# Filling 65-row matmul operands up to 128 rows in three stages of a fused transformer kernel

### What is the reference?

```python
h = h + _L0_attn_ref(_layernorm(h), ...)           # first attention
# expert stage: a router and six experts of three layers, 64 -> 64 -> 64 -> 64, the best two mixed
rh = relu(features @ router_w1 + router_b1)
h1 = relu(einsum('bsd,edh->bseh', features, expert_w1) + expert_b1)
h2 = relu(einsum('bseh,ehf->bsef', h1, expert_w2) + expert_b2)
expert_out = einsum('bsef,efo->bseo', h2, expert_w3) + expert_b3
# second attention: 8 heads of 64 channels
qkv = x @ Wqkv + bqkv
attn = softmax(einsum('bnqh,btqh->bnth', q, k) * d ** -0.5, axis=1)
av = einsum('bnnh,bnqh->bnqh', attn, v)            # only the diagonal of attn is used
out = av.reshape(b, n, d * h) @ W0 + b0
# last stage: hidden layer of 256, gate over 8 experts, one expert a token
H = gelu(xf @ W1 + b1); probs = softmax(H @ Wg + bg)
out = out + where(assign == e, probs[:, e:e + 1] * (H @ Wd[e] + bd[e]), 0)
```

### Which lines change?

Eight float32 operands get 128 rows instead of 65: `xT` of the expert stage and of the last stage, `xqkv`, the weights `rw1`, `ew1`, `w_qk` and `w1`, and `wv`, which is computed on the chip. The new rows of the activations are ones, those of the weights are zeros, so that no product changes its value. Shapes of results, the order of work and all column counts stay.

```diff
 phase_f:
-        xT = sb("xT", [C + 1, QA])
+        xT = sb("xT", [P, QA])
-                dve.memset(xT[C:C + 1, :], 1.0).then_inc(set_up, 1)
+                dve.memset(xT[C:P, :], 1.0).then_inc(set_up, 1)
 phase_c:
-                act.activation(wv[:].rearrange("c j h o -> c j (h o)"), pb[0:C + 1, 2:5, :], ACT.Copy).then_inc(wv_ready, 1)
+                act.activation(wv[0:C + 1].rearrange("c j h o -> c j (h o)"), pb[0:C + 1, 2:5, :], ACT.Copy).then_inc(wv_ready, 1)
 phase_d:
-        xT = sb("xT", [C + 1, RT * P])
+        xT = sb("xT", [P, RT * P])
-                pool.memset(xT[C:C + 1, :], 1.0).then_inc(set_up, 1)
+                pool.memset(xT[C:P, :], 1.0).then_inc(set_up, 1)
 build_program:
-        xqkv = keep("xqkv", [C + 1, XT * P])
+        xqkv = keep("xqkv", [P, XT * P])
-        wv, b0, bg = keep("wv_out", [C + 1, 3, H1, C]), ...
+        wv, b0, bg = keep("wv_out", [P, 3, H1, C]), ...
-        rest_of_l1 = ((xqkv[C:C + 1, :], 1.0), (ones[:], 1.0), ...)
+        rest_of_l1 = ((xqkv[C:P, :], 1.0), (wv[C:P], 0.0), (ones[:], 1.0), ...)
 LATER (the weights that are loaded during first attention):
-("rw1", C + 1, 32), ("ew1", C + 1, 3, P), ("w_qk", C + 1, H1, 3, P), ("w1", C + 1, 2, P)
+("rw1", P, 32), ("ew1", P, 3, P), ("w_qk", P, H1, 3, P), ("w1", P, 2, P)
 layout, on the host:
+    full_rows = lambda v: np.concatenate([v, np.zeros((P - v.shape[0],) + v.shape[1:], np.float32)], 0)
     (full_rows is put around rw1, ew1, w_qk and w1)
```

More of the change, by code:

```diff
@@ L2042, in build_program @@
         ones = keep("ones", [C, 1])
-        wv, b0, bg = keep("wv_out", [C + 1, 3, H1, C]), keep("b0", [P, C]), keep("bg", [E1, 1])
+        wv, b0, bg = keep("wv_out", [P, 3, H1, C]), keep("b0", [P, C]), keep("bg", [E1, 1])
         bd3, iota8 = ctx.enter_context(nc.sbuf_tensor("bd3", [3, E1 * C], BF16)), keep("iota8", [P, RT, E1])
-        rest_of_l1 = ((xqkv[C:C + 1, :], 1.0), (ones[:], 1.0), (nmx_all[:], 0.0), (es_all[:], 1.0), (diag_all[:], 0.0))
+        rest_of_l1 = ((xqkv[C:P, :], 1.0), (wv[C:P], 0.0), (ones[:], 1.0), (nmx_all[:], 0.0), (es_all[:], 1.0), (diag_all[:], 0.0))
         wvT, w0, bd = keep("wvT", [C, 3, H1, C + 1]), keep("w0", [C, H1, C]), keep("bd", [1, E1 * C])
@@ L2051, in build_program @@
     return nc
-LATER = (("wp", P, C + P), ("rw1", C + 1, 32), ("rw2", 33, E0), ("ew1", C + 1, 3, P), ("ew2", P, 3, P), ("eb2", P, 3),
-         ("ew3", P, 3, P), ("eb3", 1, 3 * P), ("iota", P, FT, E0), ("x_row_of", P, XT), ("w_qk", C + 1, H1, 3, P),
-         ("w1", C + 1, 2, P), ("wg", P, 2, E1), ("wd", P, 2, E1 * C))
+LATER = (("wp", P, C + P), ("rw1", P, 32), ("rw2", 33, E0), ("ew1", P, 3, P), ("ew2", P, 3, P), ("eb2", P, 3),
+         ("ew3", P, 3, P), ("eb3", 1, 3 * P), ("iota", P, FT, E0), ("x_row_of", P, XT), ("w_qk", P, H1, 3, P),
+         ("w1", P, 2, P), ("wg", P, 2, E1), ("wd", P, 2, E1 * C))
 INDICES = ("row_of", "k_row_of", "v_row_of", "x_row_of")
@@ L2179, in layout @@
     d["wp"] = wp.reshape(P, C + P)
-    d["rw1"] = with_bias(a["L0_ffn_router_w1"], a["L0_ffn_router_b1"])
+    d["rw1"] = full_rows(with_bias(a["L0_ffn_router_w1"], a["L0_ffn_router_b1"]))
     d["rw2"] = with_bias(a["L0_ffn_router_w2"], a["L0_ffn_router_b2"])
     w = a["L0_ffn_expert_w1"].reshape(3, 2, C, C).transpose(2, 0, 1, 3).reshape(C, 3, P)
-    d["ew1"] = np.concatenate([w, a["L0_ffn_expert_b1"].reshape(1, 3, P)], 0)
+    d["ew1"] = full_rows(np.concatenate([w, a["L0_ffn_expert_b1"].reshape(1, 3, P)], 0))
     for k, n in (("ew2", "L0_ffn_expert_w2"), ("ew3", "L0_ffn_expert_w3")):
@@ L2193, in layout @@
     w = np.concatenate([a["L1_attn_Wqkv"], a["L1_attn_bqkv"][None]], 0)
-    d["w_qk"] = np.tile(w.reshape(C + 1, 3, C, H1).transpose(0, 3, 1, 2), (1, 1, 1, 2))
+    d["w_qk"] = full_rows(np.tile(w.reshape(C + 1, 3, C, H1).transpose(0, 3, 1, 2), (1, 1, 1, 2)))
     d["wv1T"] = w.reshape(C + 1, 3, C, H1).transpose(2, 1, 3, 0)
@@ L2197, in layout @@
     d["b0"] = np.broadcast_to(a["L1_attn_b0"], (P, C))
-    d["w1"] = with_bias(a["L1_ffn_W1"], a["L1_ffn_b1"]).reshape(C + 1, 2, P)
+    d["w1"] = full_rows(with_bias(a["L1_ffn_W1"], a["L1_ffn_b1"])).reshape(P, 2, P)
     d["wg"] = a["L1_ffn_Wg"].reshape(2, P, E1).transpose(1, 0, 2)
```

### Where does the old version spend its time?

How to read it: one execution, slowest core, us unless ns; L and a number is a source line. 1 busy time by engine, 2 the same in 40 slices (tenths; PEclk the granted TensorE clock), 3 DMA queues, 4 the chain that set the end, 5 groups by cost and what they waited for, 6 DMA issues and landing times. The chain is left out here.

```text
span 1602.0 us, 33094 instructions; the slowest of 8 cores (1563.4 to 1602.0 us)
## 1 busy us (share of the span) xinstructions
PE 1437.0 (90%) x9919; PEld 856.0 (53%) x9919; DVE 1191.8 (74%) x2235; ACT 988.5 (62%) x1984; POOL 450.2 (28%) x466
## 2 busy tenths in 40 slices
PE   2999989568999999999998899579999999999968
PEld 2777756224434433333333554468888888886422
DVE  3677746557989999887756445259999999999634
ACT  3455556235656666777776334129999999999330
POOL 5778831350010000000000242434444444430202
PEclk9899979668999999999999688559999999999659
DMA  5000005991620000000000000000000000000000
GB/s 72 11 2 3 2 21 104 217 132 59 119 71 15 2 1 2 1 1 2 1 2 1 16 7 7 20 7 1 2 1 1 1 1 1 1 1 1 1 1 11
DMA packets 42479, 36.95 MB, mean 23 GB/s; under 512 B 33201, under 2 KB 37812, under 8 KB 42245
## 3 DMA queue, kind: packets, MB, share of 16 engines
q1 hardware_dynamic: 39382, 28.16, 9.4%
q0 software_dynamic: 2608, 6.67, 2.2%
q10 hardware_dynamic: 320, 0.00, 0.0%
HBM read 21.60 MB, written 13.22 MB: 22 GB/s over the span
## 5 line engine op out<-in xcount | busy, mean ns | idle before, releaser
L1012 DVE TENSOR_REDUCE t_mx<-t_ps 128x1 f32<-128x454 f32 (+1 forms) x721 | 416.5, 623 | 86.7 <-PE t_ps L812 72.5
L1136 ACT ACTIVATE rows<-t_ps 128x832 f32<-128x832 f32 (+7 forms) x550 | 334.9, 655 | 158.9 <-PE t_ps L831 155.9
L1620 DVE TENSOR_REDUCE nmx_all<-c_ps 128x1 f32<-128x912 f32 (+3 forms) x416 | 379.7, 974 | 30.3 <-PE c_ps L1539 29.1
L1708 ACT ACTIVATE c_ps<-c_ps,nmx_all 128x912 f32<-128x912 f32 (+3 forms) x416 | 372.1, 900 | 32.5 <-DVE nmx_all L1620 30.8
L1539 PE MATMUL c_ps<-c_stackq,c_stackk 128*128 128x456 f32 (+2 forms) x1456 | 359.5, 386 | 10.3 <-DVE c_stackk L1613 6.3
L1539 PEld LDWEIGHTS c_ps<-c_stackq,c_stackk 128*128 128x128 f32 (+1 forms) x1456 | 253.3, 188 | 82.2 <-issue 59.9
L812 PE MATMUL t_ps<-Ks,Qs 96*128 96x454 bf16 (+1 forms) x700 | 252.7, 374 | 24.4 <-DMA Qs<-q_parts 14.9
L831 PE MATMUL t_ps<-Qs,Ks 99*128 99x416 bf16 (+7 forms) x1100 | 230.0, 293 | 15.7 <-DVE Qs L1022 5.7
L843 PE MATMUL t_ps<-rows,V 128*17 128x416 f32 (+6 forms) x2200 | 193.9, 423 | 0.4 <-ACT rows L1136 0.3
L831 PEld LDWEIGHTS t_ps<-Qs,Ks 99*128 99x128 bf16 (+1 forms) x1100 | 98.5, 101 | 117.9 <-issue 72.7
L812 PEld LDWEIGHTS t_ps<-Ks,Qs 96*128 96x128 bf16 x700 | 65.5, 98 | 162.0 <-issue 146.0
(11 more groups left out here) (254 smaller groups left out, 1744.5 us busy)
## 6 DMA issues: line engine op xcount, KB each, us to landing
Ks<-k_parts SPq DMA_DIRECT2D x18, 396.0 KB, 24.2
k_parts<-XH SPq DMA_DIRECT2D x9, 288.0 KB
h_rows<-rows SPq DMA_DIRECT2D x2, 896.0 KB, 8.6
v_rows<-V SPq DMA_DIRECT2D x2, 850.0 KB, 46.0
h_rows<-rows SPq DMA_DIRECT2D x2, 768.0 KB
Qs<-q_parts SPq DMA_DIRECT2D x6, 208.0 KB, 7.6
XH<-in_x SPq DMA_DIRECT2D x3, 378.0 KB, 5.2
XH<-in_x SPq DMA_DIRECT2D x3, 351.0 KB, 13.8
```

What stands on the lines that cost most here:

```text
L1012: dve.tensor_reduce(mx[:, t % 2, h, k:k + 1], pb[:, 5 + n % RING, 0:min(KU, N - k * KU)], AX.X, ALU.max, negate=True).then_inc(mu_free, 1)
L1136: act.activation(prob[0:m, s % 2, 2 * pair:2 * pair + 2, 0:w], scored[:, :, 0:w], ACT.Exp).then_inc(p_full, 1)
L1620: dve.tensor_reduce(nmx_all[0:w, G, n:n + 1], block_of(w, n % UT), AX.XY if len(places(n % UT)) == 2 else AX.X, ALU.max, negate=True).then ...
L1708: act.activation(scores, scores, ACT.Exp, bias=nmx_all[0:w, G, n:n + 1], accum_out=es_all[0:w, G, n:n + 1]).then_inc(exp_done, 1)
```

### What were the times without the change?

| | |
|---|---|
| time, median of 3 runs | 1606.69 us (1605.56 to 1616.3) |
| time of the profiled execution | 1603.6 us |
| span of its slowest core | 1602.0 us |
| spans of the 8 cores | 1563.4 to 1602.0 us |
| mean granted TensorE clock, slowest core | 0.906 |
| PE busy | 1437.0 us (90%), 9919 instructions |
| DVE busy | 1191.8 us (74%) |
| ACT busy | 988.5 us (62%) |
| POOL busy | 450.2 us (28%) |

### What happened to the run time?

The kernel now needs 1.3% less time.

| | before | after |
|---|---|---|
| time, median (8 runs each) | 1609.62 us | 1589.52 us |
| ratio of after to before, 95% interval | | 0.987 (0.9846 to 0.9894) |
| time of the profiled execution | 1603.6 us | 1586.75 us |
| span of its slowest core | 1602.0 us | 1585.2 us |
| mean granted clock, core 0 | 0.906 | 0.929 |

The kernel is faster by 1.3%, about 20 us of the forecast 26. The two programs have the same matmuls in the same order; only rows differ, and one memset (of `wv`) is new.

The account below looks back on a forecast made before the run. TensorE, at 1.2 GHz on 65-row operands, was taken to bound the touched stages outside the steady attention scores. Gains of 10, 10, 4 and 2 us make 26: 1606.7 - 26 = about 1581 us, range 1560 to 1600.

Parts of the forecast that it names:

- the forecast 26: Whole kernel: total gain in us from values 10, expert stage 10, start of second attention 4 and last hidden layer 2.
- The clock rises for filled rows at equal busy time: TensorE, equally busy: 0.50 on 65 rows at 1510 to 1520 us, 1.00 on 128 rows at 1570 to 1580 us.
- The rival: Products at low clock: pauses before and between them cause it, filled rows do not raise it; 1606 us; within 1% 0.20.
- The filling costs almost nothing: All filled operands: no matmul gains a column, longer memsets keep their elements per lane, larger weight loads run far ahead.
- The values free 10 us: Value projections: 25.27 us of the chain shrink until VectorE sets the pace at 15.1 us, freeing 10 us.
- the 12.6 forecast: Value projections: TensorE needs 12.6 us instead of 25.27 at twice the clock.
- VectorE then sets the pace: 15.1 us: Value stretch: VectorE's 13 products of 0.69 us and 6 sums of 1.02 us make 15.1 us.
- The expert stage gives 10 us: Expert stage hidden layers: about 21 us lost to the low clock, half counted as gain, 10 us.
- TensorE's loss at 21 us: Expert stage: parts of 0.89 to 0.91 us, twice the full clock's need, over four groups of four tiles.
- The start of second attention gives 4 us: Start of second attention, 1040 to 1060 us: TensorE has 14.88 us in 20 at clock 0.50; 4 us counted.
- The last stage's hidden layer gives 2 us: Last stage: the hidden layer's filled rows give 2 us.

### Why was the prediction right on the cause and wrong in its terms?

The main cause, shown: the number of rows that the matmuls read. With the tiles, loads and memsets of 128 rows kept, but 65 rows read, TensorE needed 25.4 us for the value projections again, the stretch from their sums to the experts of the last stage took 41.2 us and the expert stage's matmuls 135.5 us, all as before the change; with 128 rows read they take 14.8, 35.6 and 126.8 us. The kernel went from 1609.62 to 1589.52 us.

- **The clock rises for filled rows at equal busy time.** Right for the stretch that it was read from. With 65 rows TensorE was busy 10.00 of 10 us at a granted 0.50 (1.2 GHz); with 128 rows the same projections were granted 0.73, then 0.95. The rival, that pauses make the low clock and filled rows do not raise it, falls here: the pause ahead of the projections was 2.92 us in both kernels, and TensorE did not stop until they were done. The Trainium skill, in "TensorE: Matmul & The Clock Gate", Part 1, "What's actually happening", says that the clock follows how busy the engine has been recently; here 25 us without a pause at 0.50 show that busy time alone does not raise it, and the measurement decides. As a rule for every product the step is too wide: in the second half of the last stage on core 0, with waits in between, the hidden layer took 2.77 and 2.90 us at 0.50 with 65 and with 128 rows alike.
- **The filling costs almost nothing.** Right. At an equal clock of 1.00, among the score units, six parts (matmul instructions of the profile) of a projection of 152 columns took 0.94 us with 65 rows and 0.94 us with 128. The Trainium skill, in "TensorE: Matmul & The Clock Gate", "Why this matters for your kernels", says that a single matmul over 32 rows takes the same time as one over 128; the trace agrees for 65, as long as the clock is equal. The memset of the expert stage's activations took 3.05 us for one row and for 64. The two projections, core 0 before and after:

```profile
1086.85 0.94 PE L1518 MATMUL c_ps<-xqkv,XH 65*128 65x152 f32 x6
```

```profile
1083.99 0.94 PE L1518 MATMUL c_ps<-xqkv,XH 128*128 128x152 f32 x6
```

- **The values free 10 us.** 6.5 us. TensorE came down to 14.8 us, near the 12.6 forecast, but the step "VectorE then sets the pace: 15.1 us" left out what VectorE does first in this stretch: the bias and the merge of the softmax sums, 7.25 us (1490.49 to 1497.74). The products and sums behind it took 13.4 us and the first sum into the results 0.6, so the stretch is 21.2 us long, not 15.1. With only the value projections filled it was 21.2 us too, on all eight cores.
- **The expert stage gives 10 us.** 5.9 us. Its matmuls did shrink by 8.4 us, but the step counted TensorE's time as the stage's. Once TensorE is at the upper level, GpSimd's three sums, 1.71 us a tile, pace the last tiles, and TensorE waits up to 14.8 instead of 10.7 us for the stage to end. With only this stage filled it showed the same: 124.8 us of matmuls, 139.6 us to the next stage, ratio 0.9926 (0.9876 to 0.9975). That TensorE's own share came near 10 us is partly luck. The step put TensorE's loss at 21 us and counted half of it. The 21 us took 0.89 to 0.91 us as the cost of a part, the mean length of instructions that overlap; the busy time in the same lines of the profile, 9.0 and 8.9 us for 12 parts, is 0.75 us a part. And the reason for halving, that half of the operands had 128 rows already, does not hold: on core 0 the parts of 512 columns of this second layer went from 19.1 to 12.8 us, those of the filled first layer from 18.5 to 16.7.
- **The start of second attention gives 4 us.** 2.0 us on cores 4 to 7, also when only these projections were filled, and less on cores 0 to 3 (46.0 to 45.3 us in the median). The step took TensorE as the limit there; once faster, it waits for other engines: on core 5 1.68 us for a gather, 0.83 and 0.80 us for VectorE's copies of the products, and 7.08 us for VectorE's splits ahead of the first score, against 6.31 before.
- **The last stage's hidden layer gives 2 us.** 4.8 us. The layer's own products did give about that, 0.9 to 2.5 us on the eight cores; the term left out the gate behind them. Unchanged, its first product ran at the clock that they left: 1.88 us on all cores, instead of 2.88 to 3.58. With only the hidden layer filled the stretch was 36.4 us instead of 40.4; with only the value projections filled it was 41.5.

The sum of terms was 26 us and is 20: three terms too large for engines that take over the pace, one too small for the clock's effect on neighbours. The errors cancel in part, so the time is nearer than the terms.

How rows act on the clock inside the chip is not shown, and counts between 65 and 128 were not tried. Nor is it shown what keeps some filled products at the lower level: on four cores the last 128-row products of the expert stage ran at it after the change, behind a pause of 1.75 us, and on core 2 they ran at the upper level behind the same pause. That a small neighbour runs at the level left behind is read from the traces of before and after and from the kernel with the hidden layer alone.

### What carries over to other kernels?

Look for stretches in which TensorE is busy throughout at a granted clock of 0.50 and see how many rows its operands have: filling them with zeros or ones up to 128 rows cost no matmul time here and took the longest such stretch from a granted clock of 0.50 to 0.73 and 0.95. Short parts between waits can stay at 0.50 all the same. Where the clock is 1.00 already, as among the score units (428.1 us before, 427.3 after), it gives nothing. Price the gain by what the next engine needs in the whole stretch, the work that it does first included (7.25 us of VectorE here), and add the unchanged products behind that inherit the clock.

### What did the runs show of the hardware that was not expected?

- Added rows of zeros on both sides do as much for the clock as rows of ones: the value projections with their sums took 21.2 us and the stretch behind 35.3 us, against 21.2 and 35.6.
- Products of 128 rows ran at the lower level behind products of 65 rows: six parts of the second expert layer took 5.03 us before and 3.23 us after on core 0, on the same operands.
- A memset over 64 rows took as long as one over a single row: 3.05 us for 3584 elements a row.
